# Counting edges of a graph by adding 1 per edge in DRAM, without comparing the edges of a tile

**Trace summary.** The page is one execution under the profiler, slowest core; times in us unless marked ns, Lnnn a source line. Parts: engine busy times, 40 slices in busy tenths (PEclk is TensorE's granted clock), DMA queues, the critical chain, the costliest instruction groups (busy, mean ns, idle before and its releaser), DMA issues.

```text
span 11427.6 us, 178795 instructions
## 1 busy us (share of the span) xinstructions
PE 5908.1 (52%) x62051; PEld 4895.2 (43%) x62302; DVE 3854.8 (34%) x7796; ACT 3259.7 (29%) x4796; POOL 6818.4 (60%) x6542
## 2 busy tenths in 40 slices
PE   2676666677666677771000000004903676379995
PEld 1455555555555555551000000004903665379993
DVE  3144444444444445446000000002402333434442
ACT  0233333333333333330000000003602443156660
POOL 1166776666666766667777777777877776210000
PEclk9966677766777767765555555557956877689995
DMA  2122222232222222221000000003502333256650
GB/s 68 40 81 80 77 80 81 81 81 73 81 81 74 81 75 79 72 72 32 3 19 0 0 0 0 0 0 89 172 10 70 111 113 88 84 146 186 185 183 11
DMA packets 701883, 816.96 MB, mean 71 GB/s; under 512 B 275756, under 2 KB 628296, under 8 KB 701264
## 3 DMA queue, kind: packets, MB, share of 16 engines
q1 hardware_dynamic: 466208, 690.39, 19.8%
q0 software_dynamic: 208736, 115.45, 5.9%
q10 hardware_dynamic: 26826, 9.90, 0.4%
HBM read 589.93 MB, written 225.22 MB: 71 GB/s over the span
## 4 chain that ended last, share of the span: by engine, by line
POOL 31%; PE 12%; issue 9%; DVE 2%; POOLq 1%; DMA 0%; ACT 0%; DVEq 0%; ACTq 0%; SPq 0%
POOL counts L653 29%; PE bank L952 9%; POOL arena L662 2%; PE sums L952 1%; POOLq L653 1%; PE bank L978 1%; PE bank L979 1%; PE sums L452 0%; DVE added L1240 0%; POOL arena L641 0%; PE bank L972 0%; DMA hop_parts<-arena 0%; PE bank L904 0%; PE bank L955 0%; DMA arena<-node_rows,idx 0%
## 5 line engine op out<-in xcount | busy, mean ns | idle before, releaser
L641 POOL DMA_INDIRECT arena<-node_rows,idx x3125 | 3199.6, 1024 | 1880.1 <-issue 1239.8
L653 POOL DMA_INDIRECT counts<-OH,cell x3125 | 3337.1, 1068 | 992.7 <-issue 952.3
L952 PE MATMUL bank<-arena 128*128 x20832 | 2088.2, 252 | 2689.3 <-DVE arena L1228 2688.9
L952 PEld LDWEIGHTS bank<-arena 128*128 128x128 bf16 x20832 | 1812.1, 101 | 2718.6 <-issue 2708.0
L782 ACT ACTIVATE arena<-arena 128x1792 bf16<-128x1792 uint8 x868 | 1472.5, 1697 | 4324.9 <-DMA arena<-counts 3599.4
L1228 DVE CAST arena<-arena 128x1792 bf16<-128x1792 uint8 x868 | 955.0, 1104 | 4321.3 <-DMA arena<-counts 3417.2
L452 PE MATMUL sums<-H,OH 128*128 128x64 bf16 (+1 forms) x20550 | 900.5, 218 | 929.3 <-DVE OH L420 928.6
L452 PEld LDWEIGHTS sums<-H,OH 128*128 128x128 bf16 x20550 | 882.4, 115 | 958.6 <-DVE OH L420 958.3
L1143 DVE TENSOR_TENSOR arena<-bank,arena 128x256 f32<-128x256 f32 x875 | 345.2, 394 | 1551.7 <-DMA arena<-node_rows,idx 1339.3
L420 DVE TENSOR_SCALAR OH<-iota,local 128x256 bf16<-128x256 bf16 x3425 | 700.3, 299 | 0.0
L904 PE MATMUL bank<-w2e,hidden_v 128*128 128x128 f32 x3000 | 685.0, 364 | 0.0
(11 more groups left out here) (197 smaller groups left out, 5957.6 us busy)
## 6 DMA issues: line engine op xcount, KB each, us to landing
arena<-counts SPq DMA_DIRECT2D x1736, 224.0 KB
counts<-U SPq DMA_DIRECT2D x124, 1568.0 KB
arena<-in_edge_attr SPq DMA_DIRECT2D x125, 400.0 KB
arena<-node_rows,idx POOLq DMA_INDIRECT x3125, 2.5
counts<-OH,cell POOLq DMA_INDIRECT x3125
hop_parts<-arena ACTq DMA_DIRECT2D x2, 4704.0 KB, 19.7
digits<-H SPq DMA_DIRECT2D x12, 781.2 KB
X<-digits SPq DMA_DIRECT2D x250, 37.5 KB
```

The source lines that it names most:

```text
L641: e.indirect_dma_start(out=rows[:, q, k, :], out_offset=None, in_=node_rows, in_offset=bass.IndirectOffsetOnAxis(ap=idx[:, q, k:k + 1], ax ...
L653: e.indirect_dma_start(out=put_to, out_offset=bass.IndirectOffsetOnAxis(ap=cell[:, t:t + 1], axis=0), in_=weight[:, t:t + 1], in_offset=No ...
L952: mm = nc.tensor.matmul(o, ring[:, a, b, :], moving, start=False, stop=False)
```

**Timings so far.**

- median of 3 runs: 11396.44 us
- the profiled execution, its span: 11429.36 us, 11427.6 us
- busy: PE, VectorE, ScalarE, GpSimd: 5908.1, 3854.8, 3259.7, 6818.4 us
- chain of waits: share of GpSimd, of PE: 31%, 12%
- of it the writing of cells, L653: 29%
- gathers issued up to 700 us: 132, busy 133.7 us, between them 56.4 us: the first at about 700 - 133.7 - 56.4 = 510 us
- markings of row ends, L630: 25, the first at 57.27 us, busy 40.5 us, between them 7.3 us: done at about 105 us

**Task.**

```python
x_t = leaky_relu(x @ W1n + b1n) @ W2n + b2n
e_t = leaky_relu(edge_attr @ W1e + b1e) @ W2e + b2e
agg = segment_sum(x_t[src] * e_t * dp_scale, dst)
x   = layernorm(x + layernorm(x + agg * res_w) * gamma + beta)
# second layer, with a loop at each node
row, col = concat([src, loops]), concat([dst, loops])
deg = segment_sum(1, col); w = rsqrt(deg)[row] * rsqrt(deg)[col]
h = x
for _ in range(2):
    h = segment_sum(w[:, None] * h[col], row)
x = layernorm(x + h @ W.T + b)
```

**Modification.**

- The cell of each edge is now written by an indirect DMA that adds 1 to the byte in DRAM. One transfer takes one edge of each of 128 tiles (the tiles own different rows, so no cell occurs twice in it). 128 transfers make a group of 128 tiles; there are 25 groups (24 full, and one of 53 tiles), so 3200 transfers.
- The 25 groups are in 5 batches. In a batch, 4 to 6 groups take turns, and a transfer of a group waits for the landing of the group's transfer before it.
- The first batch (5 groups, 640 transfers) stands ahead of the gathers in GpSimd's order. The second (6 groups) is ahead of the gathers of hop rows, and the other three (14 groups) after them. The first hop goes over the rows in four segments, the last rows first.
- The matrix is zeroed in rows of 12,544 bytes from a zero tile, at most four blocks under way: 24 blocks ahead of the node stage's loads in SyncE's order, the other 100 between the loads of edge groups 1 and 2. The load of x follows them.
- The comparison of edges, its digits of node numbers, its loads, its PE and ScalarE work, and its two VectorE operations per group are gone, and so are the transposed copies of src and dst as inputs.

```diff
     RB = -(-(N + T) // (4 * P)) * 4
     PITCH = 1 << 14
...
-    SEGS = [[(0, 48), (48, 80), (80, 100), (100, 112), (112, RB)], [(0, RB)]]
+    TG = -(-T // P)
+    TILES = [min(P, T - P * g) for g in range(TG)]
+    BATCHES = [range(0, 5), range(19, TG), range(14, 19), range(9, 14), range(5, 9)]
+    NBAT = len(BATCHES)
+    LANES = max(len(b) for b in BATCHES)
+    SEGS = [[(80, RB), (48, 80), (24, 48), (0, 24)], [(0, RB)]]
     NS = len(SEGS[0]) - 1
-    HEAD = 12
-    assert RB == G - 1 and BG * IG == B and BG % 2 == 0 and BG // 2 == 7
+    FILLS = 24
...
     def _(e):

+            for to, of, landed in ((row_t, dst, s_row), (cell, src, s_src)):
+                e.dma_start(to[full_groups], of[0:(TG - 1) * P * P].rearrange("(g p i) -> p g i", p=P, i=P))\
+                    .then_inc(landed, 16)
+                e.dma_start(to[0:TILES[-1], TG - 1, :], of[(TG - 1) * P * P:E].rearrange("(p i) -> p i", i=P))\
+                    .then_inc(landed, 16)
+            for n, groups in enumerate(BATCHES):
+                for a, edge in enumerate((groups[0] * P * P, min((groups[-1] + 1) * P * P, E) - 1)):
+                    e.dma_start(bound_i[0:1, a, n:n + 1], row_of(dst[edge:edge + 1], None)).then_inc(s_bnd, 16)
             e.dma_start(dst_g[0:G, :], dst.rearrange("(g e) -> g e", e=GE)).then_inc(s_dg, 16)
-            e.dma_start(src_g[0:G, :], src.rearrange("(g e) -> g e", e=GE)).then_inc(s_gsrc, 16)
...
+            e.wait_ge(s_zt, 1)
+            def zero_counts(n):
+                if n >= 4:
+                    e.wait_ge(s_fill0[n % 4], 16 * (n // 4))
+                    e.sem_inc(s_zeroed, 1)
+                e.dma_start(counts[n * P:(n + 1) * P, 0:COLS], zero_t).then_inc(s_fill0[n % 4], 16)
+            for n in range(FILLS):
+                zero_counts(n)
...
-            for n in range(N_DIGITS):
-                e.wait_ge(s_digit, n + 1)
-                for to in DIGIT_ROWS[n]:
-                    e.dma_start(digits[to:to + 1, :].rearrange("a (g e) -> (a g) e", e=GE),
-                                digit[n % 3][0:G, :]).then_inc(s_digst[n % 3], 16)
...
-            for a in range(3):
-                e.wait_ge(s_digst[a], 16 * stores_to(a, N_DIGITS))
-            e.wait_ge(s_zt, 1)
+            e.wait_ge(s_endst, 16 * TG)
+            e.dma_start(ends, row_ends[0:RB * P, :].rearrange("(r p) a -> r (p a)", p=P)).then_inc(s_endld, 16)
 
 
             def load_features(i, g, q):
@@ -549,24 +533,24 @@
                 e.dma_start(ea[:, q, :, :],
                             edge_attr[bass.ds(first, GE), :].rearrange("(p k) f -> p k f", k=K))\
                     .then_inc(s_ea[q], 16)
-                e.wait_ge(s_gram, through(step(g - 1, S - 1)))
-                e.sem_inc(s_turn["sync"], 1)
-                e.dma_start(left[2:8, :], digits[6:12, bass.ds(first, GE)]).then_inc(s_f, 16)
-                e.dma_start(right[0:6, :], digits[0:6, bass.ds(first, GE)]).then_inc(s_f, 16)
                 e.wait_ge(s_msg, through(step(g - 2, S - 1)))
                 e.sem_inc(s_turn["sync"], 1)
                 e.dma_start(idx[:, q, :], src[bass.ds(first, GE)].rearrange("(p k) -> p k", k=K))\
                     .then_inc(s_idx[q], 16)
-                if not isinstance(g, int) or g < RB:
-                    e.dma_start(counts[bass.ds(g * P, P), 0:COLS].rearrange("p (n z) -> p n z", z=ZW),
-                                zero_t.unsqueeze(1).to_broadcast([P, 8, ZW])).then_inc(s_fill0, 16)
-            over_groups(e, load_features)
-
-
-            e.wait_ge(s_xz, 1)
-            e.dma_start(X[:, 0:B - 1, :],
-                        x[0:(B - 1) * P, :].rearrange("(b p) f -> p b f", p=P)).then_inc(s_xld, 16)
-            e.dma_start(X[0:NL, B - 1, :], x[(B - 1) * P:N, :]).then_inc(s_xld, 16)
+            def zero_rest():
+                for n in range(FILLS, RB + 4):
+                    if n < RB:
+                        zero_counts(n)
+                    else:
+                        e.wait_ge(s_fill0[n % 4], 16 * (n // 4))
+                        e.sem_inc(s_zeroed, 1)
+                e.wait_ge(s_xz, 1)
+                e.dma_start(X[:, 0:B - 1, :],
+                            x[0:(B - 1) * P, :].rearrange("(b p) f -> p b f", p=P)).then_inc(s_xld, 16)
+                e.dma_start(X[0:NL, B - 1, :], x[(B - 1) * P:N, :]).then_inc(s_xld, 16)
+            over(e, G, load_features, apart=1, between=zero_rest)
...
+            e.wait_ge(s_parts, 1)
             for h in range(2):
                 for seg in range(len(SEGS[h])):
-                    if h == 0:
-                        for q in range(2):
-                            if seg < NS:
-                                e.wait_ge(s_put[q], e.value_load(seg_i[0:1, q, seg:seg + 1], min_val=1,
-                                                                 max_val=16 * K * ((G + 1) // 2)))
-                                e.sem_inc(s_turn["sync"], 1)
-                            else:
-                                e.wait_ge(s_put[q], 16 * K * ((G + 1 - q) // 2))
+                    if h == 0 and seg < NS:
+                        e.wait_ge(s_batch, e.value_load(seg_i[0:1, seg:seg + 1], min_val=1, max_val=NBAT))
+                        e.sem_inc(s_turn["sync"], 1)
+                    elif h == 0:
+                        e.wait_ge(s_batch, NBAT)
                     for ig in range(IG):
                         load_counts(h, seg, ig)
...
+            for g in range(TG):
                 e.indirect_dma_start(
-                    out=row_ends, out_offset=bass.IndirectOffsetOnAxis(ap=end_i[0:G, k:k + 1], axis=0),
-                    in_=ones_ff[0:G, 0:1], in_offset=None).then_inc(s_endst, 16)
+                    out=row_ends, out_offset=bass.IndirectOffsetOnAxis(ap=end_i[0:TILES[g], g:g + 1], axis=0),
+                    in_=ones_ff[0:TILES[g], 0:1], in_offset=None).then_inc(s_endst, 16)
+
+            landed = [0] * LANES
+
+            def add_edges(b):
+                for i in range(P):
+                    for n, g in enumerate(BATCHES[b]):
+                        if landed[n]:
+                            e.wait_ge(s_one[n], 16 * landed[n])
+                        e.indirect_dma_start(
+                            out=put_to,
+                            out_offset=bass.IndirectOffsetOnAxis(ap=cell[0:TILES[g], g, i:i + 1], axis=0),
+                            in_=one_u8[0:TILES[g], :], in_offset=None, compute_op=ALU.add).then_inc(s_one[n], 16)
+                        landed[n] += 1
+                for n in range(len(BATCHES[b])):
+                    e.wait_ge(s_one[n], 16 * landed[n])
+                e.sem_inc(s_batch, 1)
+
+            e.wait_ge(s_cells, 1)
+            e.wait_ge(s_segs, 1)
+            e.wait_ge(s_zeroed, e.value_load(seg_i[0:1, NS:NS + 1], min_val=1, max_val=RB))
+            e.sem_inc(s_turn["gpsimd"], 1)
+            add_edges(0)
...
-            def put_cells(g):
-                q = g % 2
-                if g >= 2:
-                    e.wait_ge(s_put[q], 16 * K * (g // 2))
-                for t in range(g * K, (g + 1) * K):
-                    e.indirect_dma_start(
-                        out=put_to,
-                        out_offset=bass.IndirectOffsetOnAxis(ap=cell[:, t:t + 1], axis=0),
-                        in_=weight[:, t:t + 1], in_offset=None,
-                        bounds_check=RB * P * PITCH - 1, oob_is_err=False).then_inc(s_put[q], 16)
...
-            e.wait_ge(s_fill0, 16 * RB)
-            e.wait_ge(s_cells, 1)
-            for g in range(HEAD):
-                put_cells(g)
+            e.wait_ge(s_zeroed, RB)
+            add_edges(1)
             gather_hop(0)
-            for g in range(HEAD, G):
-                put_cells(g)
+            for b in range(2, NBAT):
+                add_edges(b)
             gather_hop(1)
...
-            def mark_same(g, q, s):
-                w = W_OF[s]
-                e.wait_ge(s_gram, through(step(g, s)))
-                if s == 0:
-                    e.wait_ge(s_eq, g + 1)
-                nc.scalar.activation(same[q][:, tiles(s), :],
-                                     bank[5][:, 0:w * P].rearrange("p (k e) -> p k e", e=P),
-                                     ACT.Relu, bias=one, scale=-1.0).then_inc(s_same, 1)
...
-            def compare_edges(g, s):
-                w = W_OF[s]
-                if s == 0:
-                    e.wait_ge(s_f, 32 * (g + 1))
-                    e.wait_ge(s_near, g + 1)
-                e.wait_ge(s_same, through(step(g, s) - 1))
-                nc.tensor.matmul(bank[5][:, 0:w * P], ident_b[:, :],
-                                 pick[:, 0:w, :].rearrange("p k e -> p (k e)"), start=True, stop=False)
-                for k in range(w):
-                    edges = slice((Q * s + k) * P, (Q * s + k + 1) * P)
-                    mm = nc.tensor.matmul(bank[5][:, k * P:(k + 1) * P], left[:, edges], right[:, edges],
-                                          start=False, stop=(k == w - 1))
```

(215 more changed lines are left out.)

39 lines of the change are left out of this document (6 added, 33 removed).

**Estimate beforehand.** The prediction took GpSimd's queue of indirect DMAs to bound nearly the whole kernel before the second hop. Terms -783 - 235 - 233 + 480 + 70 + 130 = -571 us gave near 10,830; it predicted 10,850 us, between 10,500 and 11,700.

**Effect.** The edit cost 13.2% of the run time.

The kernel after takes 12889.81 us (median of 8 runs, 12882.72 to 12893.6) against 11393.68 us before (8 runs beside them): a ratio of 1.1318, 95% interval 1.1303 to 1.1333. It is slower by 1496 us. The profiled execution has a span of 12894.4 us, before 11427.6 us: 1467 us more, because the profiled execution of the kernel before was a little above the median.

What follows compares the result with a forecast made beforehand.

Steps and rivals of the forecast that it cites:

- GpSimd's queue bounds nearly the whole kernel: Before the second hop, GpSimd's indirect DMAs set the time; PE, VectorE and ScalarE work that goes away is off the path.
- 2560 transfers instead of 3125 after the edge stage, 783 us less: After the edge stage, 565 fewer transfers into the matrix at 1.386 us each: 783 us less.
- dearer descriptors: Adds into the matrix might need dearer descriptors than writes, which would eat part of the gain; no size given.
- 640 adds ahead of the gathers, +480 us, and +70 us for the zeroing: Before the first gather, 640 adds at 1.37 us: +480 us; zeroing at 239 GB/s holding group 2 longer: +70 us.
- The waits for idx beyond the first, 233 us, go: In the edge stage, index waits beyond the first, behind the comparison in SyncE's order, should go: 233 us less.
- The wait of 234.9 us for hop parts goes: The first hop's rows now come behind 768 adds, over 1000 us, so this wait goes: 235 us less.
- +130 us: The last segment has 24 blocks for 12, at some 11 us a block: 130 us more.
- The way to a slower time: Adds land after some 10 us, so rounds of five cost 10, not 6.9 us: +2000 us; chance of slower 0.20.

**Why the prediction was wrong.**

The prediction followed the right queue and had the wrong price for one instruction in it. The main cause of the slowdown: an indirect DMA that adds to DRAM holds GpSimd for 1.55 us, where one that writes held it for 0.98 us, and it is GpSimd's queue that sets the time. With the adds of the kernel after turned into plain writes of 1 and nothing else changed (sums over equal edges left out), the kernel took 10769.9 us instead of 12889.8 us; with the writes of the kernel before turned into adds and nothing else changed, it took 13175.7 us instead of 11392.1 us. In both, the time moved as the busy and idle time of that row did (2120 against 2124 us, 1784 against 1777 us). Without the dearer instruction the change is 622 us faster; with it, 1496 us slower.

- **"GpSimd's queue bounds nearly the whole kernel": right.** PE, VectorE and ScalarE lost 450 to 850 us of busy time each, and the kernel got slower. Where the matrix is written, GpSimd is the only engine at work for long stretches: in the kernel after, PE has no busy time from 5900 to 7100 us.
- **"2560 transfers instead of 3125 after the edge stage, 783 us less": the step that failed.** It priced an add at the 1.37 to 1.39 us from one plain write to the next. The add's own was 1.55 + 0.30 us, for those of the last group, with 53 rows, 2.73 + 0.30 us. From the last gather to the last transfer the trace shows 5311 us, before 4488 us: 823 us more, a term wrong by 1600 us. With plain writes in the same order that stage took 763 us less than before, so the count of transfers was right and the price was not. The prediction did name dearer descriptors, but as something that eats part of the gain.
- **"640 adds ahead of the gathers, +480 us, and +70 us for the zeroing": right for writes, half of what adds cost.** With plain writes the first gather came 491 us later, and nothing of the 70 us; with adds 1029 us later. Of the 538 us between the two, the dearer issue is an estimated 640 x 0.60 = 384 us (1.86 for 1.26 us from one to the next). The rest is the zeroing. It ran at 398 GB/s, not at the assumed 239 (4704 KB in 19.7 us are 245 GB/s, as the profile counts 1024 bytes to a KB), so it did not itself hold back the gathers, but it held up the landings of the adds: each landed 19.8 us after its start, not 4.9 us, and five in flight gave one in 3.8 us. Writes under the same zeroing still came one in 1.49 us. With these zeroings spread over the edge stage, the kernel with adds took 12682.0 us, 208 us less. That the 640 stand early was not the fault: moved behind the gathers, they made it 13377.8 us.
- **"The waits for idx beyond the first, 233 us, go": right, and too small.** These are the waits of the gathers for their indices. They are gone, and the gathers' stage fell by 480 us. The idle time between gathers put to issue fell from 1239.8 to 952.9 us as well. The trace of the kernel before shows why both stood there. SyncE waited for the matmuls of the comparison ahead of the index load of nearly every group, 4248.8 us in all. A shorter gap is put to issue, though it stands at the same place: the group that starts at 2013.29 us, after a gap of 1.66 us for the usual 0.30, had its indices issued only at 2010.25 us. Both kinds of gap stayed away when the zeroings were put back into the edge stage, and both were there (636.9 us of idx, 1216.4 us of issue) in the kernel that kept the comparison and only added. So taking the comparison away did pay, but through the loads queued behind it on SyncE and not through PE's time. One difference is left untested: the kernel before zeroed in pieces of 1,568 bytes, the kernel after and the one with the zeroings spread in rows of 12,544.
- **"The wait of 234.9 us for hop parts goes": a misread row.** GpSimd waits for hop parts, the input of a hop, before it gathers the hop's rows. It was the longest and only wait of its kind, and the prediction gave it to the first hop. It is the second hop's (in the kernel before it begins at the end of the last write, at 9673 us): GpSimd waits there for the last segment of the first hop and the new parts. The last segment now has 24 row blocks for 12, and the wait grew to 330.9 us. So -235 and +130 us were in truth +96 us, and with plain writes, too, the wait was 329.5 us.
- **The way to a slower time: near the time, by another road.** It said that an add might take 10 us to land and so stretch a round of five to 10 us, about 12,800 us. Landing took 4.9 us outside the zeroing, under the 9.3 us (5 x 1.86) of a round, and the waits for landings sum to 276.3 us, nearly all of them in the zeroing. The loss lay mainly in the issuing, not in the landing.

The lines on the waits for indices, from the trace of the kernel before: what SyncE waited for (us in total, times, longest us), then SyncE's load of indices and GpSimd's first gather of a group (start us, length us).

```profile
SPq L553 <- PE bank L864: 4248.8, 124, 47.9
```

```profile
2050.80 0.35 SPq L558 DMA_DIRECT2D idx<-in_src  x1
2053.54 1.01 POOL L641 DMA_INDIRECT arena<-node_rows,idx  x1 [7.61 <-DMA idx<-in_src]
```

With plain writes the kernel took 10769.9 us, near the 10,850 us of the forecast, but this nearness is in part luck. Of its terms, the transfers (-783 forecast, -763 measured) and the early batch (+480, +491) held. The gathers gave 247 us more than forecast (-480 for -233), the +70 us did not come, and against that the end of the kernel was 199 us worse (+94 for -235 + 130 = -105).

**What to carry to other kernels.**

When a change swaps the kind of a transfer on the engine that sets the pace, the issue cost of the new kind is the first term of the sum: some 0.6 us, times 3200, outweighed the 622 us that the rest of the change was worth. If no row has it, the forecast should carry it as an open price with a chance of its own, or it should be measured on one line of the old kernel first. And before a wait is counted as won, find out at which of its instances it stands: a row with one wait among 248 instructions may belong to the other pass.

**What the runs showed of the hardware that was not expected.**

- An indirect add of 128 single bytes to DRAM took GpSimd 1.55 us to issue and landed 4.9 us after its start; a plain indirect write took 0.96 to 0.98 us to issue. A gather of 256-byte rows landed after 2.5 us and the plain marking of 125 row ends, in the kernel before, after 2.6 us. The Trainium skill, Perfetto Trace Analysis, section "DMA Instruction — SWDGE (GPSIMD)", says that the profiler's end of such an instruction is the end of making its descriptors and not of the data's movement; the trace agrees, since an add's span of 1.55 us ends well ahead of its landing.
- The add counts 112 packets more per 128 rows than the write. GpSimd's time does not follow that count. The kernel after has 661,696 packets in GpSimd's queue and the one with plain writes 211,136; less 3072 x 112, that leaves (450,560 - 344,064) / 128 = 832 more for an add of 53 rows, which cost 1.18 us more than a write of 53 rows, where 112 more packets went with 0.57 to 0.59 us more. What GpSimd spends the time on stays open.
- Transfers with an uneven number of rows are dear: the plain marking of row ends took 0.96 us with 128 rows, 1.19 us with 125 and 1.55 us with 53; the plain writes of 1, side by side on one line of the kernel, took 0.96 us with 128 rows and 1.55 us with 53, the adds 1.55 and 2.73 us. The Trainium skill, DMA: Bandwidth & Descriptors, section "Why a DMA increments its semaphore by 16 and not by 1", says that a transfer is spread over the largest number of engines up to 16 that divides the slowest dimension of both its sides, with an exception for some direct copies; by that rule it is 16 engines for 128 rows, 5 for 125 and 1 for 53. The order of the times agrees; that the number of engines is the reason, no run shows.
- Zeroing in rows of 12,544 bytes, four blocks under way, ran at 398 GB/s. Under it an add landed after 19.8 us, four times as late as otherwise, and five adds in turn came one in 3.8 us. Plain writes in the same place came one in 1.49 us, so it was the adds above all that suffered beside large stores.
